# Context loaded once and first, layer 1 copy in its own buffers, K stacks laid out through a DRAM scratch

### Which function is being tuned?

```python
# layer 0
k = _rope((context @ k_w.T).reshape(B, L_ctx, N_HEADS, HEAD_DIM))
v = (context @ v_w.T).reshape(B, L_ctx, N_HEADS, HEAD_DIM)
ca = _attn(q, k, v) @ ca_out_w.T
...
h = gelu(xn @ ffn_w1.T + ffn_b1)
...
# layer 1
kv_c = _ln(context) @ W_kvc + b_kvc
k_c, v_c = split(kv_c)
...
```

### What does the change do?

The context is read once, at the head of the queue, in two halves of three row tiles, each as a transfer on 112 partitions and one on 13. It gets a buffer of its own (ctx_raw), which the layer norm for layer 1 rewrites once layer 0's transposes are done, and which then holds the values of layer 1. The FFN's hidden slices move to the query stack's buffer, so that ch/cl of layer 1 can be filled earlier. Transposes run half by half, and the first projection of a half needs that half only; context weights get 3 raw and 5 split buffers, and VectorE does two of their low parts. All 8 K stacks now go through DRAM: one write of srck (750 KB), three reads (375 KB each) into the stack; selector matmuls and copies of context K are gone. The rope scratch fs has one slot in place of two, and fcs shares the gate's buffer. ORDER is new in full: the transposes of layer 1 (X) stand in the FFN of layer 0.

```diff
-KCOLS = ((0, HALF), (HALF, NC))
+KCOLS = ((0, NC - HALF), (NC - HALF, NC))
...
-CRAW, CSLOTS = 2, 4
+CRAW, CSLOTS = 3, 5
+KSLOTS = 3
...
-SPREAD = (0, 1)
...
-            [("fc", layer, 0), ("fc", layer, 1)] + [("vc", layer, k) for k in range(KT)] + [("fc", layer, 2), ("fc", layer, 3)]]
+            [("fc", layer, 0)] + [("vc", layer, k) for k in range(KT)] + [("fc", layer, g) for g in range(1, NG)]]
...
-llwwnnwwwwwTwcWwxxfwwCCwhwffkkhhfkkXXXwXmXXXkmkhXmtmwffkkmmwtwwshKsKwwHwsstwmwhmvkkksskHwwtmmCfftssahhzqkkwqkCkssomqqwmd
...
+lXXXnCCwlnXXXCwwwwTwCXXCVVwwWwxxwKKffCwHKhhVfHZKwwwwwVkkkhfHkHZfwwhfwmmVkkhwVCmmtwwkwwfmKwssCCmvwwwtKHKsLkhfHskkmhkatwWm
+mkZzmthowwssKwwtdsswCmmkkkakHsszmmtstsodmmssHZaztssoazdyowwwwwwdyrrllnnwxxwwwwfwWLhffkmkmmmmCCmmmhftkLmmsskmmmmmmSmmmmtm
+mhssmmessssemmaammsstmmwssLkmmhwwwamkmmmmsCmmmtszmmossmmsssseammsswsskmmktmmatmmmessmsmdsmazoessmmsseamtmsmsssdmmamasstz
+sssssseeoaABssassadzoywwwwdyrlwrlnwwnxxXXXbuwwuwXuwDXXwuwDwwwuuDDDwwwwwwuuwwDwuuwwKwwwDuHXXwwwDuDwwwKCDDwwwwDuwwuuwwuDDH
...
+CTX_LO_ENGINES = "PPVPVPPPPPPPPPPP"
...
+        kflat = nc.dram_tensor("kflat", (2, NG, 2, P, NC), F32R).ap()
...
-        fa, fs = sb("fa", [P, 2, N]), sb("fs", [P, 2, N])
+        fa, fs = sb("fa", [P, 2, N]), sb("fs", [P, N])
         src = sb("src", [P, 2, 2, N], F32R)
-        kstc = sb("kstc", [P, 3, HG, NC], F32R)
+        kstc = sb("kstc", [P, KSLOTS, HG, NC], F32R)
...
-        vt_all = sb("vt", [P, CT, D])
-        ctx_raw = vt_all
+        vt_all, ctx_raw = sb("vt", [P, CT, D]), sb("ctx_raw", [P, CT, D])
+        values = (vt_all, ctx_raw)
...
-        fca, fcs = sb("fca", [P, 2, HALF]), sb("fcs", [P, HALF])
+        fca, fcs = sb("fca", [P, 2, HALF]), gate_all[:, 0:HALF]
...
-        hid = ch.rearrange("p k n -> p (k n)")
+        hid = qst.rearrange("p a h n -> p (a h n)")
...
+            def load_ctx(half):
+
+                tiles = slice(3 * half, 3 * half + 3)
+                rows = io["ctx"].rearrange("(t p) d -> p t d", p=CP)
+                for part in (slice(0, TP), slice(TP, CP)):
+                    sp.dma_start(ctx_raw[part, tiles, :], rows[part, tiles, :]).then_inc(s.ctx_in[half], 16)
+
+            load_ctx(0)
+            load_ctx_chunk(0)
+            load_ctx(1)
+            for i in range(1, CRAW):
+                load_ctx_chunk(i)
...
-                elif kind == "cin":
-                    if e[1]:
-                        sp.wait_ge(s.av_done, at("av_done", ("a", 1, NG - 1, 2)))
-                    else:
-                        for i in range(CRAW):
-                            load_ctx_chunk(i)
-                    sp.dma_start(ctx_raw[0:CP], io["ctx"].rearrange("(t p) d -> p t d", p=CP)).then_inc(s.ctx_in, 16)
-                elif kind == "kf":
+                elif kind == "kw":
 
                     _, layer, g = e
                     sp.wait_ge(s.fc_lo, at("fc_lo", ("hc", layer, g, 1)))
+                    sp.dma_start(f32(kflat[layer, g].rearrange("a p n -> p a n")), f32(srck[:])).then_inc(s.kw_out, 16)
+                elif kind == "kf":
+
+                    _, layer, g = e
+                    sp.wait_ge(s.kw_out, 16 * (nth["kw", layer, g] + 1))
...
-                    for j in range(HG):
-                        own = slice(HD * j, HD * (j + 1))
-                        for row, part in enumerate((0, 0, 1)):
-                            sp.dma_start(f32(kstc[HD * row:HD * (row + 1), g % 3, j, :]), f32(srck[own, part, :])).then_inc(s.kf_in[g % 3], 16)
+                    for row, part in enumerate((0, 0, 1)):
+                        sp.dma_start(f32(kstc[HD * row:HD * (row + 1), g % KSLOTS]),
+                                     f32(kflat[layer, g, part].rearrange("(h d) n -> d h n", h=HG))).then_inc(s.kf_in[g % KSLOTS], 16)
...
-                elif kind == "kc":
-
-                    _, layer, g, j, i = e
-                    if nth[e] == 0:
-                        pe.wait_ge(s.act_const, 4)
-                    pe.wait_ge(s.fc_lo, at("fc_lo", ("hc", layer, g, i)))
-                    to = bank(e)
-                    c0, c1 = KCOLS[i]
-                    for part in range(2):
-                        at_row = (7 * j + SEL["K", ("hi", "lo")[part]]) * HD
-                        mm = pe.matmul(to[0:STACK, 0:c1 - c0], selector[:, at_row:at_row + STACK], srck[:, part, c0:c1], start=(part == 0), stop=(part == 1))
-                    mm.then_inc(s.kc_full, 1)
                 elif kind == "fc":
                     _, layer, g, i = e
-                    pe.wait_ge(s.ctx_lo, at("ctx_lo", ("ctx", layer, 2 * KT - 1)))
-                    pe.wait_ge(s.c_lo, at("c_lo", ("cw", plan.ctx_at[("fc", layer, g)])))
+                    pe.wait_ge(s.ctx_lo, at("ctx_lo", ("ctx", layer, KT * i + KT - 1)))
+                    pe.wait_ge(*ctx_chunk_ready(plan.ctx_at["fc", layer, g]))
...
-                    pe.wait_ge(s.ctx_lo, at("ctx_lo", ("ctx", layer, 2 * KT - 1)))
-                    pe.wait_ge(s.c_lo, at("c_lo", ("cw", plan.ctx_at[("vc", layer, KT - 1)])))
+                    pe.wait_ge(s.ctx_lo, at("ctx_lo", ("ctx", layer, KT * (i // 3) + KT - 1)))
                     to = bank(e)
                     c = slice(i * CP, (i + 1) * CP)
                     for k in range(KT):
+                        if i == 0:
+                            pe.wait_ge(*ctx_chunk_ready(plan.ctx_at["vc", layer, k]))
...
+                elif kind == "cw" and not ctx_lo_on_pool(e[1]):
+                    i = e[1]
+                    hi, lo = ctx_chunk(CTX[i])
+                    dve.wait_ge(s.c_hi, at("c_hi", e))
+                    dve.tensor_tensor(lo, craw[:, i % CRAW, :], f32(hi), ALU.subtract).then_inc(s.c_lo_dve, 1)
...
+                    dve.wait_ge(s.ctx_full, at("ctx_full", ("ctx", 0, 2 * KT - 1)))
...
-                        act.wait_ge(s.dn_done, at("dn_done", ("dn", 2, FC - 1)))
+                        act.wait_ge(s.fc_full, at("fc_full", ("fc", 0, NG - 1, 1)))
+                        act.wait_ge(s.vc_full, at("vc_full", ("vc", 0, CT - 1)))
...
-                    before = (layer, g - 1) if g else (layer - 1, NG - 1)
-                    if before[1] in SPREAD:
-                        act.wait_ge(s.kc_full, at("kc_full", ("kc",) + before + (HG - 1, 1)))
-                    elif before[0] >= 0:
-                        act.wait_ge(*stacked(*before))
+                    written = nth["kw", layer, g]
+                    if written and i == 0:
+                        act.wait_ge(s.kw_out, 16 * written)
...
-                elif kind == "kc":
-                    _, layer, g, j, i = e
-                    c0, c1 = KCOLS[i]
-                    if j == 0 and i == 0:
-                        for used in stack_used(layer, g):
-                            act.wait_ge(*used)
-                    act.wait_ge(s.kc_full, at("kc_full", e))
-                    act.activation(kstc[0:STACK, g % 3, j, c0:c1], wk[0:STACK, plan.banks[e][0], 0:c1 - c0], ACT.Copy).then_inc(s.kc_out, 1)
...
-                    act.activation(vt_all[0:CP, i, :], wk[0:CP, plan.banks[e][0], :], ACT.Copy).then_inc(s.vc_out, 1)
+                    act.activation(values[layer][0:CP, i, :], wk[0:CP, plan.banks[e][0], :], ACT.Copy).then_inc(s.vc_out, 1)
...
```

More of the change, by code:

```diff
@@ L118 @@
 ORDER = """
-llwwnnwwwwwTwcWwxxfwwCCwhwffkkhhfkkXXXwXmXXXkmkhXmtmwffkkmmwtwwshKsKwwHwsstwmwhmvkkksskHwwtmmCfftssahhzqkkwqkCkssomqqwmd
[L120 to L126, removed]
+lXXXnCCwlnXXXCwwwwTwCXXCVVwwWwxxwKKffCwHKhhVfHZKwwwwwVkkkhfHkHZfwwhfwmmVkkhwVCmmtwwkwwfmKwssCCmvwwwtKHKsLkhfHskkmhkatwWm
+mkZzmthowwssKwwtdsswCmmkkkakHsszmmtstsodmmssHZaztssoazdyowwwwwwdyrrllnnwxxwwwwfwWLhffkmkmmmmCCmmmhftkLmmsskmmmmmmSmmmmtm
+mhssmmessssemmaammsstmmwssLkmmhwwwamkmmmmsCmmmtszmmossmmsssseammsswsskmmktmmatmmmessmsmdsmazoessmmsseamtmsmsssdmmamasstz
+sssssseeoaABssassadzoywwwwdyrlwrlnwwnxxXXXbuwwuwXuwDXXwuwDwwwuuDDDwwwwwwuuwwDwuuwwKwwwDuHXXwwwDuDwwwKCDDwwwwDuwwuuwwuDDH
+DwwwDrKKlrnlWnxxwwwwfhfhfwkkhkwwwfwmkhkmfwfkkkmtmhhfmmfssttwwmvwwwwmZsskkkkghsstmmwwwawwsVmmhzoskkkkttmmasmmzdsssttoWssb
+azLdwwHssodVwwazodHZyyrlrlVVnnbxxwLVfhfwwkwwhVmmkkmCCmmmmmKHmmtKHmssmZfmmkfmmwwwKhhHmmtKmssmmmessmmssemmasLsmmssmmHZkkmm
+tammstmsmmmssmmammzeossssemmLassmmtsskmmdaammktmmssmmmssmmzosestmssemasmmssmasmmsdastzosssessasseasssgadzoydyrrllnnxxuww
+wwwuuuwwDDDwwwuuwwwDwuwuDDwwuuDwwuDwwwwDwuwDuwwDDwuwuuDbDDDrr
 """
@@ L146, in events_by_kind @@
         w=[(n,) for n in range(len(MAIN))], mf=[(p,) for p in MOD_PHASES], silu=[()], gate=[(0,), (1,)],
-        cw=[(i,) for i in range(len(CTX))], tab=[()], cin=[(0,), (1,)], cln=[(1,)], cnrm=[(1,)],
+        cw=[(i,) for i in range(len(CTX))], tab=[()], cln=[(1,)], cnrm=[(1,)],
         ctx=[(layer, i) for layer in layers for i in range(2 * KT)], fc=ctx_keys, hc=ctx_keys,
-        kf=[(layer, g) for layer in layers for g in range(NG) if g not in SPREAD],
-        kc=[(layer, g, j, i) for layer in layers for g in SPREAD for j in range(HG) for i in range(2)],
```

(81 more changed lines are left out.)

6 lines of the change are left out of this document (3 added, 3 removed).

### What did one profiled run look like?

One profiled execution on the slowest core, in us unless ns is written; L12 is line 12 of the kernel. 1 busy time (PEld: TensorE's weight loads), 2 busy tenths in 40 slices (PEclk: granted clock), 3 DMA queues, 4 the chain that ended last, 5 costly groups with the idle time before them and its releaser, 6 DMA issues.

```text
span 534.3 us, 8968 instructions; the slowest of 8 cores (520.6 to 534.3 us)
## 1 busy us (share of the span) xinstructions
PE 443.6 (83%) x3120; PEld 351.3 (66%) x3120; DVE 374.3 (70%) x746; ACT 283.4 (53%) x580; POOL 197.7 (37%) x177
## 2 busy tenths in 40 slices
PE   1448999899959898765997799999898988868996
PEld 0437887687844555464775698877787645548885
DVE  4556999887984675638568846787667778775445
ACT  7335677443521956233555578872465536617662
POOL 3331312810451668414034402252414345641330
PEclk9997999999975798866998799999899979887999
DMA  6872253431243032253676234540112230033561
GB/s 193 230 186 75 80 177 100 138 100 40 82 126 86 8 93 78 67 163 85 217 229 206 95 94 148 173 117 3 43 56 51 67 75 2 2 83 109 162 217 35
DMA packets 30786, 57.32 MB, mean 107 GB/s; under 512 B 3898, under 2 KB 3898, under 8 KB 30742
## 3 DMA queue, kind: packets, MB, share of 16 engines
q1 hardware_dynamic: 30742, 56.75, 36.5%
HBM read 51.67 MB, written 0.46 MB: 98 GB/s over the span
## 4 chain that ended last, share of the span: by engine, by line
PE 57%; DVE 21%; DMA 12%; issue 4%; ACT 3%; POOL 2%; SPq 1%; DVEq 0%; ACTq 0%
DMA sb_vt<-ctx 8%; PE wk L64 6%; PE wk L66 6%; PE wk L65 6%; PE ps_max L723 5%; PE ps_o L772 5%; PE ps_s L753 5%; DMA sb_raw<-main 4%; PE wk L644 3%; PE ps_o L790 3%; PE ps_max L64 2%; PE ps_max L65 2%; PE ps_max L66 2%; DVE sb_mx L954 2%; DVE sb_xm L976 2%
## 5 line engine op out<-in xcount | busy, mean ns | idle before, releaser
L1182 POOL TENSOR_TENSOR sb_w_lo_parts<-sb_raw,sb_w_hi_parts 128x512 fp32r<-128x512 f32 x54 | 74.2, 1383 | 116.9 <-ACT sb_w_hi_parts L1030 116.8
L1125 ACT ACTIVATE sb_pt<-ps_s 125x448 f32<-125x448 f32 (+1 forms) x128 | 64.0, 542 | 53.0 <-PE ps_s L753 49.8
L954 DVE TENSOR_REDUCE sb_mx<-ps_max 112x1 f32<-112x376 f32 x128 | 65.6, 544 | 34.2 <-PE ps_max L723 31.5
L1030 ACT ACTIVATE sb_w_hi_parts<-sb_raw 128x512 fp32r<-128x512 f32 x112 | 66.1, 622 | 28.9 <-DMA sb_raw<-main 27.8
L842 DVE TENSOR_TENSOR sb_w_lo_parts<-sb_raw,sb_w_hi_parts 128x512 fp32r<-128x512 f32 x58 | 45.9, 810 | 21.1 <-ACT sb_w_hi_parts L1030 20.1
L723 PE MATMUL ps_max<-sb_kstc,sb_qst 96*112 96x376 f32 x128 | 46.5, 403 | 11.8 <-DVE sb_mx L954 10.4
L753 PE MATMUL ps_s<-sb_qst,sb_kstc 98*125 98x224 f32 (+1 forms) x256 | 51.0, 309 | 6.2 <-ACT sb_pt L1125 5.5
L753 PEld LDWEIGHTS ps_s<-sb_qst,sb_kstc 98*125 98x125 f32 (+1 forms) x256 | 40.4, 203 | 17.5 <-ACT sb_pt L1125 9.3
L837 DVE CUSTOM_DVE_ANT_0 sb_raw<-sb_raw,sb_cond_row 128x512 f32<-128x512 f32 x48 | 36.2, 773 | 7.8 <-DMA sb_raw<-main 7.7
L723 PEld LDWEIGHTS ps_max<-sb_kstc,sb_qst 96*112 96x112 f32 x128 | 23.1, 195 | 26.6 <-issue 24.6
L1187 POOL TENSOR_TENSOR sb_cw_lo_parts<-sb_craw,sb_cw_hi_parts 128x512 fp32r<-128x512 f32 x16 | 22.0, 1376 | 49.4 <-ACT sb_cw_hi_parts L1036 49.4
(11 more groups left out here) (146 smaller groups left out, 1214.1 us busy)
## 6 DMA issues: line engine op xcount, KB each, us to landing
sb_raw<-main SPq DMA_DIRECT2D x160, 256.0 KB, 3.3
sb_kstc<-sb_srck SPq DMA_DIRECT2D x48, 93.8 KB, 2.2
sb_craw<-ctxw SPq DMA_DIRECT2D x16, 256.0 KB, 3.1
sb_vt<-ctx SPq DMA_DIRECT2D x2, 1500.0 KB
sb_row_bias<-rows SPq DMA_DIRECT2D x4, 224.0 KB, 3.5
sb_res<-x SPq DMA_DIRECT2D x1, 448.0 KB, 4.4
out<-sb_res SPq DMA_DIRECT2D x2, 224.0 KB, 2.4
sb_cos<-cos SPq DMA_DIRECT2D x1, 375.0 KB, 6.4
```

The costliest lines, as they stand in the source:

```text
L954: dve.tensor_reduce(mx2[:, u // 4, u // 2 % 2, u % 2:u % 2 + 1], ps_max[0:TP, b, 0:HALF], AX.X, ALU.max).then_inc(s.max_free, 1)
L1030: act.activation(split_chunk(c)[0], raw[:, i % RAW, :], ACT.Copy).then_inc(s.w_hi, 1)
L1125: act.activation(probs(p, g, c)[:, j, :, :], ps_s[0:kp, nth[e] % 2, 0:2 * N].rearrange("p (a n) -> p a n", a=2), ACT.Exp, scale=SCALE).the ...
L1182: pool.tensor_tensor(lo, raw[:, i % RAW, :], f32(hi), ALU.subtract).then_inc(s.w_lo_pool, 1)
```

### What were the times without the change?

| | |
|---|---|
| time, median of 3 runs | 536.22 us (536.2 to 539.74) |
| span of the profiled execution, slowest core | 534.3 us |
| spans of the 8 cores | 520.6 to 534.3 us |
| PE busy | 443.6 us (83%) |
| DVE busy | 374.3 us (70%) |
| ACT busy | 283.4 us (53%) |
| POOL busy | 197.7 us (37%) |
| DMA | 57.32 MB, mean 107 GB/s |

### What was expected?

The prediction took the kernel as bound by TensorE except where it starves, most in the two stretches that the change rewrites. Its sum was 536.2 - 12 - 10 - 7 + 3 = 510.2 us, predicted as 510, range 496 to 527.

### Did it help?

Run time went down by 4.3%.

The kernel after takes 513.48 us, median of 4 runs, beside 536.21 us of the kernel before: 22.7 us less, a ratio of 0.957 (95% interval 0.9535 to 0.961). The forecast was 510 us, within 496 to 527. Their ratios to the kernel before can differ from the quotient of these medians by 0.002.

The account below looks back on a forecast made before the run.

Parts of the forecast that it names:

- The second load, 12 us: 225 to 245 us: the second context transfer goes away, gaining 12 us, the 10.6 idle and a little low clock.
- Coming first, 10 us: First 45 us: context transfer ahead of modulation weights returns about a third of 29.9 us PE idle, 10 us.
- K stacks through DRAM, 7 less 3: Context K: dropped selector matmuls and copies gain 7 us; DRAM writes, larger reads and single rope scratch cost 3 us.
- the 11 counted: Context K: 64 selector matmuls at about 0.17 us each, 11 us of PE in all, of which 7 taken.
- The strongest way to a slower kernel: In-order queue: DRAM writes hold reads and weights, about 5 us per 8 stacks, near 547 us; slower by over 1%: 0.04.

### Why the prediction came out, and which of its steps did not hold

The main cause of the 22.7 us is the new order of layer 1's work, and next to it the end of the stall behind the second context load. In the profiles of before and after, layer 1's two attentions are 18.3 us shorter; layer 0's FFN, where the stall stood, is 9.9 shorter; and layer 0's attentions take 4.7 back. Later runs, in which the kernel before took 543.8 us in place of 536.2, separate the two. It took 526.4 with the second load left out. With the load also moved to the head and split, and the K stacks through DRAM, but in the old order, it took 526.6 us. The complete change took 513.9, so the new order, with the buffers that it needs, gained 12.8 net.

The prediction had the load and no term for the order of layer 1's work. Its sum (12 for the load, 10 for coming first and 7 for the matmuls gained, 3 lost, 510.2 us) landed near the 513.5 measured by luck: gains of 10 and of 7 less 3 that were not there stood in for the 12.8 that it lacked.

**The second load, 12 us: right in place, and its cause was named too broadly.** Layer 0's FFN went from 70.6 to 61.1 us with the load left out, 9.5 of the 12 forecast. The granted clock of 225 to 245 us, of which the prediction counted a little, did not come back (0.68 before, 0.66 after). The whole kernel gained 17.4 us by it in the later runs. The part beyond 9.5 came with a lower granted clock of the kernel before in them, a mean of 0.86 to 0.90 over the cores against 0.91 to 0.92 with one load; its cause stays open. The prediction took the 18.8 us on the chain as the price of the load. Two thirds of what it cost the stage was the price of its shape. In the kernel before, the last 2.5 us of the first load and the last 4.4 us of the second have a DMA share of 0.33, with PE idle in the first:

```profile
40.00:42.50 2.50, 0.00 (x0) 0.00 (x0) 0.00 (x0) 0.00 (x0) 0.00 (x0) 0.50 0.33 125
...
237.00:241.40 4.40, 2.31 (x21) 2.12 (x20) 0.00 (x0) 1.03 (x3) 0.00 (x0) 1.00 0.33 125
```

A mean share of a third is what a third of the 16 DMA engines at work would give; the view does not tell the engines apart. In the kernel after, whose loads are split in 112 and 13 partitions, the share from 8 to 12 us is 1.00 at 240 GB/s:

```profile
8.00:12.00 4.00, 2.11 (x9) 1.75 (x9) 0.00 (x0) 3.98 (x6) 0.00 (x0) 1.00 1.00 240
```

The Trainium skill, "DMA: Bandwidth & Descriptors", in the section on why a DMA increments its semaphore by 16, says that a transfer uses the largest number of engines up to 16 that divides the slowest dimension of both of its sides; for 125 that is 5 of 16, or 0.31. The trace's 0.33 agrees. The second load in its old place shows the same, weights moving beside it both times: until 237 us in the kernel before, and the whole of its 10.7 us with the loads only split.

```profile
222.60:237.00 14.40, 7.08 (x37) 6.45 (x38) 8.83 (x15) 4.64 (x9) 5.38 (x8) 0.64 0.64 182
```

```profile
218.70:229.40 10.70, 3.78 (x17) 3.15 (x17) 8.38 (x15) 3.47 (x6) 5.38 (x8) 0.63 1.03 251
```

With both loads kept and only split, the kernel took 525.0 us against 539.6, and layer 0's FFN 64.2 us, 6.4 of the 9.5 that leaving out the second load gave.

**Coming first, 10 us: missed.** PE was indeed busy 21.9 us of the first 45 in place of 15.1, and those 6.8 us are not gained: work only moved ahead of other work. In the old order, moving the single load to the head and splitting it left the kernel at 526.8 us beside 526.4. What the start does gain is the split: with both loads in their old places but split, layer 0's self-attention ended at 97.2 us, against 101.2 with the split load at the head and 102.7 before. So being first costs 4.0 us there. A load at the head pushes everything behind it; x, which landed in 4.4 us before, took 12.1. The step that failed was to count idle PE time in a window as time that filling it returns. Layer 0's two attentions even grew, from 221.1 to 225.8 us; with the load at the head and the K stacks through DRAM, but the old order, they took 218.9. The context's norm for layer 1 now stands at their end, on the chain: 216.89 to 222.41 us, 5.5 us of GpSimd and VectorE. That is near the 5.8 us by which they took longer in the new order, run on the same chip (224.7); no run took the norm away from there, so that this is all of it is argued and not shown. With both loads split in their old places the two took 215.3, about 10 us less than in the kernel after; the new order with such loads was not tried.

**K stacks through DRAM, 7 less 3: missed, it is worth nothing.** Alone it gave a ratio of 1.0005 (0.9956 to 1.0054). 64 matmuls and 32 copies went, and the kernel did not get shorter. Added to the kernel with the single load at the head, the same step took PE's busy time from 435.1 to 430.0 us, about 5 in place of the 11 counted, and left the span at 517.3, medians over the cores: the PE time came back as idle time. The step that failed was to price matmuls at a share of their PE time in stages that do not end by PE alone. The strongest way to a slower kernel, a queue held by each round trip, did not come either: the reads land in 7.4 us in place of 2.2, and nothing on the chain waits for them.

**What had no term: the order in layer 1.** Layer 0's FFN lasts 60 to 61 us whatever else is in it: 61.1 with one load in the old order, 60.0 with layer 1's work taken out of it, 60.3 with it in. Its PE was busy only 50.3 of 60.1 us without that work, and transfers of weights were the largest part of the chain of waits there, 31.6%; that they set its length is argued from this. The new order puts eight context transposes and the first K projections there. With them put back behind the FFN, that stage stayed at 60.0 us, layer 1's self-attention went from 66.7 to 80.3, and the kernel from 513.9 to 528.4 us. The old order took 75.9 us in that self-attention, so against it the filling is worth about 9 us. The other half is the order inside layer 1's cross-attention: put back alone, it took the stage from 93.0 to 101.7 us and the kernel to 519.9, on a second chip.

Between the kernel after with that stage in the old order and the kernel after itself, PE does the same 683 matmuls there and VectorE the same 130 instructions, in 75.0 or 63.5 us. Most of the extra is in a few SBUF to SBUF instructions. Groups of VectorE in this stage, kernel before (core 4), mean ns after the busy us:

```profile
L984 DVE TENSOR_SCALAR sb_xm<-sb_xm,sb_cols 128x224 f32<-128x224 f32 x4 | 5.2, 1291 | 0.1
L966 DVE CAST sb_mhl<-sb_mx 112x4 bf16<-112x4 f32 x8 | 5.0, 626 | 0.3
L860 DVE TENSOR_SCALAR sb_gate<-sb_ident,sb_gate_cols 128x128 f32<-128x128 f32 x4 | 4.5, 1182 | 0.0
```

and in the kernel after (core 4):

```profile
L1002 DVE TENSOR_SCALAR sb_xm<-sb_xm,sb_cols 128x224 f32<-128x224 f32 x4 | 2.8, 697 | 0.1
L984 DVE CAST sb_mhl<-sb_mx 112x4 bf16<-112x4 f32 x8 | 1.8, 230 | 0.3
...
L873 DVE TENSOR_SCALAR sb_gate<-sb_ident,sb_gate_cols 128x128 f32<-128x128 f32 x4 | 0.9, 283 | 0.0
```

These three are 14.7 us against 5.5, 9.2 of the 12.9 us by which the two kernels differ (76.4 and 63.5 us of VectorE on these cores). By the order alone, in the kernel after with and without the old order of the stage, they are 13.3 against 5.5, 7.8 of 11.5 us. They are slow where GpSimd is at work, as the last section shows. How much of the 8.7 us is theirs, and how much is the order's fewer waits, was not tried.

### What carries over to other kernels?

When a transfer is on the chain of waits, read the DMA share while it is the only thing that moves: the 0.33 here was the sign of a transfer that spread badly, and a split into 112 partitions and a rest gave two thirds of what removing it gave to its stage. Idle PE time of a window is a gain only if what ends the window also moves. Look for a stage whose length does not follow its matmuls, as 305 or 355 took 60 us here, and put other stages' work there. Taking matmuls out of stages that PE does not bound gave nothing: 5 us less of PE, and the same time.

### What did the runs show of the hardware?

The same VectorE work took five times as long when it fell beside GpSimd. The four instructions that write sb_gate, in the timelines of the two engines (start, us, engine), kernel before:

```profile
461.33 2.09 POOL L1215 TENSOR_TENSOR sb_xa<-sb_xa,sb_pt 125x896 f32<-125x896 f32 x1
461.43 4.50 DVE L860 TENSOR_SCALAR sb_gate<-sb_ident,sb_gate_cols 128x128 f32<-128x128 f32 x4
...
463.50 2.15 POOL L1217 TENSOR_TENSOR sb_xa<-sb_xa,sb_pt 125x896 f32<-125x896 f32 x1
```

and kernel after, where they begin in a gap of GpSimd (which ends at 440.54) and are nearly through when it goes on:

```profile
438.43 2.11 POOL L1221 TENSOR_TENSOR sb_xa<-sb_pt 125x896 f32<-125x896 f32 x1 [2.03 <-ACT sb_pt L1134]
...
440.78 0.88 DVE L873 TENSOR_SCALAR sb_gate<-sb_ident,sb_gate_cols 128x128 f32<-128x128 f32 x4
...
441.52 2.10 POOL L1224 TENSOR_TENSOR sb_xa<-sb_xa,sb_pt 125x896 f32<-125x896 f32 x1 [0.98 <-ACT sb_pt L1134]
```

4.50 us against 0.88. Before, two of the four took 2.07 and 2.12 us, beginning just after a GpSimd instruction and ending 0.1 us after it, and the other two 0.27 each; after, all took 0.28 or 0.29. The Trainium skill, "SBUF — State Buffer", section "Who interferes with whom", says that an instruction of this kind can take the port pair that VectorE shares with GpSimd, and that the one that comes second waits for the whole instruction; these starts and ends agree. So does the cast that writes sb_mhl: on the 8 cores of the kernel before it took at most 0.18 us in each of the 171 cases in which GpSimd was idle, and up to 2.03 us beside it.

The transfer on 125 partitions was the other surprise: 1.5 MB took 17.3 to 19.9 us on the eight cores, and 10.7 to 13.0 as 112 and 13 partitions.
